# Token tiles with three x buffers, half-tile normalisation in the first output stage, and the router inside the attention

## The edit

The eight x tiles of the first chunk are loaded into three buffers, their issues ahead of everything else in SyncE's program; a tile's statistics, its Ln/Exp, its scale and offset (lb) and its normalisation (ap) are separate steps, and ap of tile t+1 stands behind the transposes of tile t. The value weights are loaded after the first x tile, the first weight blocks after the first two statistics. All eight tiles of the second chunk are prepared inside the first output stage, one in 15 output tiles, from half tiles (columns 0 to 2047 and 2048 to 4095) in one buffer xh: each half is loaded once for its statistics and once more for its normalisation. The four weight groups of the second chunk follow one another, both of the key block first. The router of four tiles at a time runs as six steps at units 10 to 24 of each attention and shares the two PSUM buffers of the transposes; its vector operations work on four tiles at once where the operation allows it.

```diff
+REST = [(b, hf) for b in range(2, 37) for hf in range(2)]
+GROUPS = [[(0, 0), (1, 0), (0, 1), (1, 1)] + REST, [(0, 0), (0, 1), (1, 0), (1, 1)] + REST]
...
+ROUTER = {10: ("rq", 0), 11: ("rc", 0), 12: ("r1", 0), 13: ("r2", 0), 14: ("r3", 0),
+          16: ("rg", 0), 18: ("rq", 1), 19: ("rc", 1), 20: ("r1", 1), 21: ("r2", 1),
+          22: ("r3", 1), 24: ("rg", 1)}
...
+            if i in ROUTER:
+                kind, hf = ROUTER[i]
+                if kind in ("rq", "rc", "rg"):
+                    transposes(kind, 2 * c + hf)
+                else:
+                    ev.append((kind, 2 * c + hf))
...
+    for t in range(NT):
+        ev.append(("ld", t))
+    ev += [("st", 0), ("rs", 0), ("lb", 0), ("ap", 0)]
+    for t in range(NT):
+        if t + 1 < NT:
+            ev += [("st", t + 1), ("rs", t + 1)]
+        turn(t, 0)
+        turn(t, 1)
+        if t + 1 < NT:
+            ev.append(("lb", t + 1))
+        turn(t, 2)
+        turn(t, 3)
+        if t + 1 < NT:
+            ev.append(("ap", t + 1))
+        ev.append(("vr", t))
+        if t in (4, 5):
+            group(0, t - 4)
+    group(0, 2)
+    group(0, 3)
     attention(0)
     experts(0)
+
     for o in range(128):
         ev.append(("out", o))
...
+        k, s = divmod(o, 15)
+        t = NT + k
+        if t < 2 * NT:
             if s == 0:
...
+                if k == 0:
+                    ev.append(("h", t, 0))
+                ev += [("sh", t, 0), ("h", t, 1)]
+            elif s == 3:
+                ev += [("sh", t, 1), ("rs", t), ("h", t, 2)]
+            elif s == 4:
+                ev.append(("lb", t))
+            elif s == 6:
+                ev += [("aph", t, 0), ("h", t, 3)]
             elif s == 9:
...
+                ev.append(("aph", t, 1))
+                if t + 1 < 2 * NT:
+                    ev.append(("h", t + 1, 0))
+            elif 10 <= s < 14:
+                turn(t, s - 10)
             elif s == 14:
...
+                ev.append(("vr", t))
+    for k in range(4):
+        group(1, k)
...
+    norm0 = [QC[:, 1024:5120], R[:, 2304:4352].bitcast(BF16)]
+    xh = xnT[:, 7 * 4096:8 * 4096].bitcast(F32)
...
+        o = (8 + 8 * (t % 3)) * CH
+        return QC[:, o:o + 8192].bitcast(F32)
...
+            if e[0] == "ld":
                 t = e[1]
...
+                if t >= 3:
+                    E.wait_ge(a_xn, t - 2)
+                E.dma_start(out=stage(t), in_=dx[t * 128:(t + 1) * 128, :]
+                            ).then_inc(d_x[t % 3], 16)
+                if t == NT - 1:
+                    E.dma_start(out=dif[:, 0:S + 128], in_=ddif).then_inc(d_dif, 16)
+            elif e[0] == "h":
+                _, t, j = e
+                if j in (1, 2):
+                    E.wait_ge(v_sh, 2 * (t - NT) + j)
+                elif j == 3:
+                    E.wait_ge(a_xh, 2 * (t - NT) + 1)
+                elif t == NT:
                     E.wait_ge(p_q, NG)
...
+                else:
+                    E.wait_ge(a_xh, 2 * (t - NT))
+                E.dma_start(out=xh, in_=dx[t * 128:(t + 1) * 128,
+                                             (j % 2) * 2048:(j % 2 + 1) * 2048]
+                            ).then_inc(d_h, 16)
...
+        E.wait_ge(d_x[0], 16)
...
+                elif c == 0:
+                    E.wait_ge(v_var, 2 + b)
+                elif b == 0:
...
+            elif e[0] == "rq":
+                _, n, r = e
+                E.wait_ge(v_vr, 8 * (r // 2) + 8)
+                E.wait_ge(*taker[n - 2])
+                for j in range(4):
+                    mm = E.transpose(psTb[n % 2][0:RD, j * 128:(j + 1) * 128],
+                                     qrb[4 * (r % 2) + j], ident[:, :])
+                mm.then_inc(p_t, 1)
+            elif e[0] == "rc":
+                _, n, r = e
+                E.wait_ge(*taker[router_batch["rq", r]])
+                E.wait_ge(*taker[n - 2])
+                for j in range(4):
+                    o = (r % 2) * 512 + j * 128
+                    mm = E.matmul(psT[n % 2][:, j * NE:(j + 1) * NE], gT2[0:RD, o:o + 128],
+                                  keysT[:, :], start=True, stop=True)
+                mm.then_inc(p_t, 1)
...
+                else:
+                    hf = e[2]
+                    E.wait_ge(d_h, 16 * (4 * (t - NT) + hf + 1))
+                    for j in range(4):
+                        o = 24 * hf + 6 * j
+                        op = E.bn_stats(st[:, o:o + 6], xh[:, j * 512:(j + 1) * 512])
+                    op.then_inc(v_sh, 1)
+                    if hf == 0:
+                        continue
+                    E.wait_ge(v_sh, 2 * (t - NT) + 2)
+                E.wait_ge(v_own, own)
+                if t >= 2:
+                    E.wait_ge(a_rstd, t - 1)
+                E.bn_aggr(mv[t % 2], st).then_inc(v_var, 1)
+            elif e[0] == "lb":
+                t = e[1]
                 E.wait_ge(v_var, t + 1)
                 E.wait_ge(a_rstd, t + 1)
...
+                if 2 <= t < NT + 2:
+                    E.wait_ge(a_xn, min(t - 1, NT))
+                else:
+                    E.wait_ge(a_xh, max(0, 2 * (t - 1 - NT)))
+                E.scalar_tensor_tensor(c_lb[t % 2], mv[t % 2][:, 0:1], -1.0, c_rstd[t % 2],
+                                       ALU.mult, ALU.mult).then_inc(v_lb, 1)
...
+            elif e[0] == "r1":
+                r = e[1]
+                E.wait_ge(*taker[router_batch["rc", r]])
+                for j in range(4):
+                    op = E.max(r_m8a[:, j, :], r_s[:, j, :])
+                op.then_inc(v_own, 1)
+                own += 1
+                E.wait_ge(v_own, own)
+                for j in range(4):
+                    op = E.match_replace(r_s2[:, j, :], r_m8a[:, j, :], r_s[:, j, :], -1.0e30)
+                op.then_inc(v_own, 1)
+                own += 1
+                E.wait_ge(v_own, own)
+                for j in range(4):
+                    op = E.max(r_m8b[:, j, :], r_s2[:, j, :])
+                op.then_inc(v_own, 1)
+                own += 1
...
+            elif e[0] == "aph":
+                _, t, hf = e
+                E.wait_ge(d_h, 16 * (4 * (t - NT) + 3 + hf))
+                E.wait_ge(v_lb, t + 1)
...
+                E.activation(normed(t)[:, hf * 2048:(hf + 1) * 2048], xh, AF.Identity,
+                             bias=c_lb[t % 2], scale=c_rstd[t % 2]).then_inc(a_xh, 1)
```

More of the change, by code:

```diff
@@ L38, in blocks_of @@
     return c * NT + i % NT + 1
-GROUPS = [(0, 0), (1, 0), (0, 1), (1, 1)] + [(b, hf) for b in range(2, 37) for hf in range(2)]
-NG = len(GROUPS)
+REST = [(b, hf) for b in range(2, 37) for hf in range(2)]
+GROUPS = [[(0, 0), (1, 0), (0, 1), (1, 1)] + REST, [(0, 0), (0, 1), (1, 0), (1, 1)] + REST]
+NG = len(GROUPS[0])
 NB = 37
-LAST_GROUP = [max(i for i, g in enumerate(GROUPS) if g[0] == b) for b in range(NB)]
+LAST_GROUP = [[max(i for i, g in enumerate(gs) if g[0] == b) for b in range(NB)]
+              for gs in GROUPS]
+ROUTER = {10: ("rq", 0), 11: ("rc", 0), 12: ("r1", 0), 13: ("r2", 0), 14: ("r3", 0),
+          16: ("rg", 0), 18: ("rq", 1), 19: ("rc", 1), 20: ("r1", 1), 21: ("r2", 1),
+          22: ("r3", 1), 24: ("rg", 1)}
 def schedule():
@@ L57, in transposes, with turn @@
         ev.append((kind, n) + what)
[L59 to L64, removed]
+    def turn(t, b):
+        transposes("tb", t, b)
     def group(c, k, lo=0, hi=NK):
@@ L209, in build_program @@
     keysT = sb("keysT", [RD, NE], BF16)
-    cols = sb("cols", [128, 40], F32)
+    cols = sb("cols", [128, 82], F32)
     xn4 = xnT[:, :].rearrange("p (t k n) -> p t k n", k=NK, n=128)
@@ L235, in build_program, with stats @@
            dif[:, 0:2304].bitcast(BF16).rearrange("p (k n) -> p k n", n=VR)]
-    tmp = [QC[:, 4096:6144].bitcast(F32), wr[:, 7168:8192].bitcast(F32), R[:, 6656:7168]]
+    norm0 = [QC[:, 1024:5120], R[:, 2304:4352].bitcast(BF16)]
+    xh = xnT[:, 7 * 4096:8 * 4096].bitcast(F32)
     def stage(t):
[L239 to L244, removed]
-    def normed(t):
[L247 to L264, removed]
+        o = (8 + 8 * (t % 3)) * CH
+        return QC[:, o:o + 8192].bitcast(F32)
+    def normed(t):
+        return norm0[t % 2] if t < NT else wr[:, 0:4096]
+    def stats(t):
+        return R[:, 9000 + 48 * (t % 2):9048 + 48 * (t % 2)] if t < NT else \
+            wr[:, 7168:7264].bitcast(F32)
+    qrb = [cols[:, 8 * t:8 * t + 8].bitcast(BF16) for t in range(NT)]
+    c_eps = cols[:, 64:65]
+    c_t1 = cols[:, 65:66]
+    c_rstd = [cols[:, 66:67], cols[:, 67:68]]
+    c_lb = [cols[:, 68:69], cols[:, 69:70]]
+    mv = [cols[:, 70:72], cols[:, 72:74]]
+    r_z = cols[:, 74:78]
+    r_rz = cols[:, 78:82]
+    rt = zgT[:, 2048:4096].bitcast(F32)
+    r_s = rt[:, 0:256].rearrange("p (t e) -> p t e", e=NE)
+    r_s2 = rt[:, 256:512].rearrange("p (t e) -> p t e", e=NE)
+    r_ex = rt[:, 512:768].rearrange("p (t e) -> p t e", e=NE)
+    r_mask = rt[:, 768:1024].rearrange("p (t e) -> p t e", e=NE)
```

(196 more changed lines are left out.)

55 lines of the change are left out of this document (2 added, 53 removed).

## The program it belongs to

```python
xn = _layernorm(x, axis=-1)
x = x + attn(xn, Wq, Wkv, Wo) + ffn(xn, A_w, B_w, Wq_w, keys)

# attn: 32 query heads of 128, one shared key and value head
q = (xn @ Wq).reshape(b, s, 32, 128)
k, v = split(xn @ Wkv)
scores = einsum('bqhd,bkd->bhqk', q, k) * scale + alibi_bias, causal
out = softmax(scores) @ v, reshaped, @ Wo

# ffn: router, 16 of 64 experts of rank 8
scores = einsum('bsr,er->bse', xn @ Wq_w.T, keys)
top_vals, top_idx = jax.lax.top_k(scores, 16)
gate = softmax(top_vals) scattered to 64 experts
out = ((xn @ A_w.T) * gate repeated 8 times) @ B_w.T * 2
```

## The kernel as it stood

| what | value |
|---|---|
| time, 3 runs | 3258.18 us |
| profiled execution: time / span of its slowest core (core 7) | 3254.94 / 3253.3 us |
| spans of the 8 cores | 3243.8 to 3253.3 us |
| TensorE busy | 2958.8 us (91%) |
| VectorE busy / ScalarE busy | 1680.9 (52%) / 1478.6 us (45%) |
| first score matmul of chunk 1 | 218.5 us |
| first output stage, last matmul | 1534.1 us |
| first score matmul of chunk 2 | 1595.5 us |
| TensorE busy from 60 to 150 us, granted clock | 37.46 of 90 us, 0.59 |
| TensorE busy from 1000 to 1010 us | 0.50 of 10 us |
| VectorE busy from 1900 to 2000 us | 89.29 of 100 us |

### One profiled run, no edit

How to read it: one execution, slowest core, us unless ns; L and a number is a source line. 1 busy time by engine, 2 the same in 40 slices (tenths; PEclk the granted TensorE clock), 3 DMA queues, 4 the chain that set the end, 5 groups by cost and what they waited for, 6 DMA issues and landing times.

```text
span 3253.3 us, 69406 instructions; the slowest of 8 cores (3243.8 to 3253.3 us)
## 1 busy us (share of the span) xinstructions
PE 2958.8 (91%) x25536; PEld 2086.3 (64%) x25536; DVE 1680.9 (52%) x2277; ACT 1478.6 (45%) x2481; POOL 59.5 (2%) x116
## 2 busy tenths in 40 slices
PE   2469999999987999998899999999999989999999
PEld 2335555555546888887465565665655555888888
DVE  3346666566621222212489889898898980111101
ACT  3226666666630011001288888888888881000000
POOL 0000000000000000000000000000000000000000
PEclk7679999999998999999999999999999999999999
DMA  7112222222245776756221211212112115565663
GB/s 208 54 31 49 53 53 41 52 53 49 44 85 131 180 169 150 169 133 157 43 38 28 40 27 28 40 27 40 28 28 40 27 29 100 128 154 136 144 146 103
DMA packets 92659, 263.12 MB, mean 81 GB/s; under 512 B 10416, under 2 KB 76208, under 8 KB 76208
## 3 DMA queue, kind: packets, MB, share of 16 engines
q0 software_dynamic: 16016, 155.76, 26.2%
q1 hardware_dynamic: 39456, 69.35, 7.0%
q10 hardware_dynamic: 36864, 33.57, 3.0%
HBM read 380.83 MB, written 33.55 MB: 127 GB/s over the span
## 4 chain that ended last, share of the span: by engine, by line
PE 81%; issue 6%; ACT 6%; DVE 4%; DMA 2%; ACTq 0%; DVEq 0%; SPq 0%
PE psS L592 27%; PE psQ L509 27%; PE psV L562 7%; PE psS L527 6%; PE psT L536 5%; PE psS L595 3%; ACT R L778 3%; PE psV L509 2%; PE psV L463 1%; DVE QC L694 1%; ACT R L790 1%; DVE QC L610 1%; ACT R L802 1%; DMA QC<-x 1%; PE psT L545 1%
## 5 line engine op out<-in xcount | busy, mean ns | idle before, releaser
L509 PE MATMUL psQ<-xnT,wr 128*128 128x512 bf16 x4480 | 1064.9, 382 | 60.7 <-DVE QC L694 32.1
L592 PE MATMUL psS<-R,QC 128*128 128x256 bf16 x8192 | 939.2, 273 | 2.9 <-DVE zgT L699 2.9
L592 PEld LDWEIGHTS psS<-R,QC 128*128 128x128 bf16 x8192 | 800.6, 98 | 97.6 <-issue 3.9
L718 DVE SCALAR_TENSOR_TENSOR R<-difsb,psS 128x1024 f32<-128x1024 f32 (+7 forms) x768 | 672.9, 904 | 315.0 <-PE psS L527 308.4
L509 PEld LDWEIGHTS psQ<-xnT,wr 128*128 128x128 bf16 x4480 | 415.7, 98 | 500.2 <-issue 96.9
L778 ACT COPY R<-psT 128x1024 bf16<-128x1024 bf16 (+7 forms) x768 | 563.4, 770 | 322.3 <-PE psT L536 321.9
L723 DVE TENSOR_REDUCE att<-R 128x1 f32<-128x128 f32 (+15 forms) x512 | 658.5, 1286 | 54.6 <-DVE R L718 2.3
L731 DVE TENSOR_TENSOR wr<-psS,wr 128x256 f32<-128x256 f32 x256 | 108.1, 424 | 851.9 <-PE psS L595 556.0
L790 ACT ACTIVATE R<-R,att 128x128 bf16<-128x128 f32 (+15 forms) x342 | 416.5, 1218 | 21.7 <-DVE att L723 21.7
L562 PEld LDWEIGHTS psV<-vS,R 128*128 128x128 bf16 x4352 | 271.0, 97 | 210.7 <-issue 152.7
L562 PE MATMUL psV<-vS,R 128*128 128x128 bf16 x4352 | 326.2, 219 | 71.6 <-ACT R L778 68.8
(11 more groups left out here) (114 smaller groups left out, 1070.7 us busy)
## 6 DMA issues: line engine op xcount, KB each, us to landing
wr<-wblk POOLq DMA_DIRECT2D x74, 1024.0 KB, 8.5
R<-wo POOLq DMA_DIRECT2D x32, 2304.0 KB, 18.2
wr<-x SPq DMA_DIRECT2D x256, 128.0 KB, 3.5
out<-wr ACTq DMA_DIRECT2D x256, 128.0 KB, 3.6
QC<-x SPq DMA_DIRECT2D x8, 2048.0 KB, 10.0
xnT<-x SPq DMA_DIRECT2D x6, 2048.0 KB, 10.5
R<-x SPq DMA_DIRECT2D x2, 2048.0 KB, 10.0
difsb<-dif SPq DMA_DIRECT2D x2, 1088.0 KB, 16.8
```

The source lines that it names most:

```text
L509: mm = E.matmul(bank_of(g)[:, :], wslot[b % 2][:, kk, :], xn4[:, half * 4:half * 4 + 4, kk, :], start=(kk == 0), stop=(kk == NK - 1))
L592: E.matmul(ps, qc3[:, k, t * 128:(t + 1) * 128], wo_slot[f % 2][:, k, :], start=(k == 0), stop=False)
L718: E.scalar_tensor_tensor(sp[u % 2][:, off:off + w], dif[:, at:at + w], SLOPES[i // NT], psS[:, o:o + w], ALU.mult, ALU.add).then_inc(v_s, 1)
```

## Measured

Slower: a run takes 1.4% more time than it did.

The kernel after takes 3304.47 us, the median of 4 runs (3302.46 to 3309.32), beside 3258.85 us before on the same chip (3256.11 to 3259.98). The ratio is 1.0143, with an interval of 1.0126 to 1.0161. The range of the prediction ended at 3196 us. The profiled execution has spans of 3269.2 to 3307.7 us on its 8 cores (3243.8 to 3253.3 us before): all are longer, and they lie 38 us apart where they lay 10 us apart.

The account below looks back on a forecast made before the run. The first stage was taken as bound by a loop through VectorE, ScalarE and TensorE, the engines mostly waiting for each other. Sum: 3258 - 55 - 12 - 32 + 10 + 3 = 3172 us, range 3150 to 3196 us.

Parts of the forecast that it names:

- term of 3 us for stalls of the first output stage: First output stage: half tiles read twice, their waits in the queue that loads residual pieces; 3 us added.
- the strongest way to a slower kernel: First output stage: blocking residual loads starve every output tile, costing over 100 us, some 3270 us in all; slower 0.03.
- The wait at the start of the output stage: Between the stages: TensorE's wait goes with transposes six output tiles later, about 9 us, plus 3 us from the lower clock.
- The first stage: Loop through VectorE, ScalarE and TensorE: normalisation and router leave it, 21.6 us a tile becomes some 14.2; 55 us saved.
- The turn between the chunks: Last output tile to first scores, 61 us: only four weight groups remain, some 29 us; 32 us saved.
- The router in the attentions: Both attentions: the router now runs inside them, VectorE nearly full in the second; 10 us added over both.

## Looking back

### Why the prediction was wrong

The forecast was 3172 us, the measured time 3304 us. In the median core the stages together came out 125 us above the forecast, and 108 us of that lie in the first output stage.

**Main cause.** The step that failed is the prediction's term of 3 us for stalls of the first output stage. With the 12 us that were to be saved at its start, the stage was to shrink by 9 us; it grew by 99 us in the median core (556.6 to 655.5 us) and by 116 us in the slowest one. Every output tile needs a residual piece, 128 KB of x that is added to it, and SyncE can issue such loads at most three pieces ahead. The change puts four loads of 1 MB, each half of a token tile, into the same program and the same queue for each of the second chunk's eight token tiles, and all but the first of them behind a wait on VectorE or ScalarE. This does two separate things. The wait holds up the issue of the next pieces: with the half tiles issued two pieces later and nothing else changed the stage took 623.8 us, 32 us less. And the megabyte goes through the queue ahead of the pieces: with loads of 64 KB in the old order, which leave out most of the data, it took 587.0 us, 68 us less. With both it took 554.3 us and the kernel 3201 us, with the whole preparation of eight tiles in the stage. So the loads are the cause, and the statistics, normalisation, transposes and matmuls of the tiles are not.

**Why it was not seen.** The prediction gave no working for its 3 us, though it said that the waits stand in the queue that also loads the residual pieces. It named the starving of the output tiles as the strongest way to a slower kernel, over 100 us and 3270 us in all, and gave a slower kernel a chance of 0.03. The mechanism and its price were right there (99 us in the median core); the chance was not, and the sum left the price out. The page of before shows 3.5 us for a piece, 10.5 us for a whole x tile and 18.2 us for the output weights. An estimate from rows of before: the slack of three pieces is two or three output tiles of 3.93 us (3.49 and 0.44 us of matmuls), 8 to 12 us. A piece issued late behind 1 MB, while 2.3 MB of weights flow, took 18 to 21 us in the chain of waits of the kernel after. With four loads a tile and not one, stalls became regular: on core 5 VectorE waited 394 us for residual pieces in the stage, 16 us before.

**The wait at the start of the output stage** was forecast to go, 12 us of it. Two things were wrong. The prediction took TensorE to stand from 1000 to 1009.5 us, but the wait before those transposes of the second chunk's first tile was 17.46 us on core 7, from 992 us on, and 19.09 us on core 5:

```profile
1009.50 1.01 PE L449 MATMUL psT<-identsb,wr 128*128 128x128 bf16 x8 [17.46 <-ACT wr L759]
```

And it did not go: on core 5 TensorE stood twice, 11.03 us for a residual piece and 12.91 us before the transposes, 23.9 us in all where it had stood 19.09 us. What ended the second wait was a residual piece (21.27 us) and the normalisation behind that tile's store in ScalarE's program. Moving the transposes back does what was reckoned once the loads are out of the way: with the later issue and the loads of 64 KB together TensorE's longest stops up to these transposes were 1.4 us at the opening of the stage, 1.1 us for an addition and 0.7 us among the transposes.

**The first stage** was forecast right: 55 us saved by taking the normalisation and the router off each token tile's way through VectorE, ScalarE and TensorE, 59 us measured in the median core and 57 us on core 5, with a turn of 14.15 us where 14.2 was reckoned.

**The turn between the chunks** was forecast to save 32 us and saved 28 us (59.5 to 31.4 us in the median core). The four weight groups alone took 28.2 us, close to the 29 us reckoned; the copies between them (0.70 us each) and the time around them had no term.

**The router in the attentions** was forecast at 10 us over both; the attentions grew by 12 and 15 us, so this term was short by 17 us. Nearly all of the growth lies where the router steps stand. Between the starts of the same two of the attention's score matmuls, one ahead of these steps and one behind them, on core 5, it is 10.6 of 11.3 us in the first chunk and 14.7 of 15.6 us in the second. These are the two stretches in the kernel before, first chunk and second chunk (window, its length, then busy times of TensorE, its weight loads, VectorE, ScalarE and GpSimd, clock, DMA share, GB/s):

```profile
236.30:291.30 55.00, 52.34 (x404) 29.93 (x402) 31.99 (x52) 35.60 (x84) 1.58 (x3) 1.00 0.37 59
...
1629.90:1693.50 63.60, 59.14 (x559) 37.77 (x558) 57.99 (x53) 53.17 (x77) 1.05 (x2) 1.00 0.16 30
```

and in the kernel after:

```profile
179.70:245.30 65.60, 56.69 (x428) 32.25 (x425) 43.49 (x106) 36.42 (x86) 1.58 (x3) 0.95 0.28 49
...
1672.70:1751.00 78.30, 64.81 (x583) 41.16 (x582) 69.72 (x107) 53.78 (x79) 1.05 (x2) 0.96 0.16 28
```

The router of four tiles is some 6.2 us of vector steps, twice a chunk. In the second chunk VectorE had been busy 58 of 64 us and has little idle time to give; in the first it had been busy 32 of 55 us, and the growth came even so. Before the change, six of the second chunk's eight tiles had gone through the router in the output stage, where VectorE is idle 4 parts in 5. The timeline of the kernel after, core 5, 1677 to 1740 us, shows vector steps of the router that stand between the attention's with no gap:

```profile
1692.59 0.42 DVE L665 TENSOR_TENSOR zgT<-zgT,difsb 128x256 f32<-128x256 f32 x1
1692.93 2.21 DVE L731 SCALAR_TENSOR_TENSOR R<-difsb,psS 128x1024 f32<-128x1024 f32 x2
```

That the growth is the router's is read from its place; no run took the router out alone, and why the first chunk pays almost the whole length of the steps stays open.

**The same queue.** With the half tiles issued by ScalarE the waits of VectorE for residual pieces fell from 352 to 15 us between 925 and 1500 us, and those for output stores, which ScalarE issues, rose from 18 to 208 us, a store taking 5.7 us to land and not 2.6 (medians, core 5). In these two kernels it was each time the small transfers of the program and queue with the megabytes that were waited for. The Trainium skill, page "DMA: Bandwidth & Descriptors", section "Queues, rings and completion order", says that an issuing sequencer's row has a ring on each of the 16 DMA engines, consumed in order, and that an engine takes turns between rows packet by packet. The landing times of the stores, 5.7 us with the megabytes in their queue and 2.6 us without, agree with the order; the turns packet by packet no run here shows. Its section "Issuing engines are not separate DMA queues" says that issuing from several engines saves only sequencer time, "usually small relative to the DMA itself". Here that kernel's stage took 635.3 us and the one with half tiles issued two pieces later on the old queue 623.8 us, so the other queue gave nothing beyond the order, which agrees as far as these runs go.

**What stays open.** The 68 us of the bytes hold both the room in the queue and the share of the engines taken from the weights and stores; no run separates these. The two kernels with loads of 64 KB rest on one time each, and the cores of one kernel lie up to 30 us apart in this stage, so the split into 32 and 68 us is good to some us only. Nor was a kernel tried that puts the half tiles on the weights' queue.

### What to carry to other kernels

When a change puts a large load, or one with a wait, into the program that feeds a small load to every step, reckon its cost by the slack of that small load: pieces ahead times the step (here 8 to 12 us) against the large load's landing beside the other traffic (here up to 20 us), times how often it comes. Issue the small loads first and the waiting one after them, and count reads done twice as bytes in front of someone. Work moved out of a stage where an engine idles into one where it is nearly full can cost its whole length: 15 us here in the second attention, for a router of two times 6.2 us that for most tiles had stood beside idle time before.

### What the runs showed of the hardware

- The landing time of a 128 KB load changes with the loads around it: 3.8 us (median, core 5) in the first output stage before, 6.2 us after, 3.5 us where the half-tile loads bring 64 KB. The longest of them took 18.7 us before and 21.3 us after: such landings came before the change too, but TensorE stood for them only after it.
- After it had stood for 11.0 and for 12.9 us TensorE ran 32 output matmuls in about 5.7 us and not 3.49 us. Over the stage the granted clock was 0.92 of full speed (0.98 before), and matmuls took 562.9 us beside 537.5 us in the kernel without the waits: a fifth of the 124 us between these two stages on core 5 is longer matmuls at the lower clock, not idle time.
- The cores part when the stage is bound by landings: it took 643.6 to 673.8 us by core after and 554.9 to 558.3 us before, on equal work.
